# Smaller projection fills, a separate first key write, an earlier scan root and fewer dummies in a four-layer kernel

### What is the reference?

```python
# layer 0, the part between the scan and its output product
_, h = jax.lax.associative_scan(comb, (f, i), axis=1)
o = _rmsnorm(o, gn, 1e-05) * jax.nn.silu(g)
attn_out = _bitlinear(o, wo, no_)          # rmsnorm, quantize to int8 steps, ternary weights
x = x + g_msa[:, None, :] * attn_out
...
# layer 1 (dense weights, products split into bf16 high and low parts)
attn = jnp.einsum('blhd,bmhd->bhlm', q, k) * scale
attn = jax.nn.softmax(attn, axis=-1)
out = jnp.einsum('bhlm,bmhd->blhd', attn, v).reshape(B, L, D)
return out @ Wproj + bproj
...
# layer 2 (ternary weights, rows quantized before each product)
attn = jax.nn.softmax(jnp.einsum('bhqd,bhkd->bhqk', q, k) * hd ** (-0.5), axis=-1)
o = jnp.einsum('bhqk,bhkd->bhqd', attn, v).transpose(0, 2, 1, 3).reshape(B, T, D)
x = x + bitlinear(o, w_proj, b_proj)
```

### Which lines change?

The projection of the last half is issued tile by tile (`more` is the second tile of a pair), and layers 1 and 2 get step tables of their own. For the second chunk the key block of the first heads is made before the query block, its two DMA writes come first and have a semaphore of their own, and the reload of keys waits for those alone. GpSimd's passes in the scan are reordered. The dummies at the end of `attention_rows` are 12 in place of 16, and in the loop of pairs one stands behind each pair in place of one behind each unit. Some semaphores get names that other blocks use.

```diff
-QK_ORDER = (0, 2, 1, 3)
+QK_ORDERS = (0, 2, 1, 3), (2, 0, 1, 3)
...
-            for c in range(CH):
+            def weigh_gates(c):
                 gates = g.g[:, c * CT:(c + 1) * CT, :]
                 pool.tensor_tensor(gates, gates, over_tiles(gn), ALU.mult).then_inc(gate_ready.sem, 1)
+
+            weigh_gates(0)
             later.layer_1(pool)
             root(0, 0)
+            weigh_gates(1)
+            root(0, 1)
             later.layer_3(pool)
-            root(0, 1)
             root(1, 0)
             root(1, 1)
             later.layer_2(pool)
...
             sp.wait_ge(*qk_out[0].upto(32))
             sp.wait_ge(*stacks.preset.upto(2))
             stacks.load_first_keys(sp, 0)
-            write_pair(1, 0)
+            for i in (2, 0):
+                for half, (src, done) in enumerate(zip(halves, (qk_high, qk_low))):
+                    sp.wait_ge(*done.upto(4 + (1 if i == 2 else 2)))
+                    out = sp.dma_start(io["qk"][half, i, :, CW:2 * CW], src[:, 1, i, :])
+                    out.then_inc((keys_out if i == 2 else queries_out).sem, 16)
             write_pair(1, 1)
-            sp.wait_ge(*qk_out[0].upto(64))
+            sp.wait_ge(*keys_out.upto(32))
             stacks.load_first_keys(sp, 1, range(4))
...
@@ attention_rows, TensorE; ScalarE, VectorE and the scaling in layer 2 take QK_ORDERS[c] in the same way
-                for n, i in enumerate(QK_ORDER):
+                for n, i in enumerate(QK_ORDERS[c]):
                     if c:
-                        pe.wait_ge(*(qk_low if dense else scaled).upto(4 * (c - 1) + n + 1))
+                        pe.wait_ge(*(qk_low if dense else scaled).upto(4 * (c - 1) + QK_ORDERS[c - 1].index(i) + 1))
...
@@ attention_rows, ScalarE
             act.wait_ge(*qk_out[0].upto(32))
             stacks.load_first_queries(act, 0)
             act.wait_ge(*stacks.preset.upto(2))
-            act.wait_ge(*qk_out[0].upto(64))
+            act.wait_ge(*keys_out.upto(32))
             stacks.load_first_keys(act, 1, (4, 5))
...
-WARM_ROWS, WARM_FIRST, WARM_UNIT, WARM_TURN, WARM_END = 16, 12, 1, 3, 5
+WARM_ROWS, WARM_FIRST, WARM_PAIR, WARM_UNIT, WARM_TURN, WARM_END = 12, 12, 1, 1, 3, 5
...
-LAST_TILES = (("flip", 0), 2), (("flip", 1), 2), (("prod", 0), 4), (("prod", 1), 5)
+LAST_TILES = {1: ((("flip", 0), 2), (("flip", 1), 2), (("prod", 0), 3), (("more", 0), 4), (("prod", 1), 5), (("more", 1), 6)),
+              2: ((("flip", 0), 4), (("flip", 1), 4), (("prod", 0), 6), (("more", 0), 6), (("prod", 1), 6), (("more", 1), 6))}
...
-        fills[step] += [x for x, after in LAST_TILES if step == LAST_HALF + after]
+        fills[step] += [x for x, after in LAST_TILES[layer] if step == LAST_HALF + after]
...
-    ring = [x for step in range(-1, steps) for x in fills_of(step)] + [("out", NH - 1)]
+    ring = [x for step in range(-1, steps) for x in fills_of(step) if x[0] != "more"] + [("out", NH - 1)]
...
@@ attention, the SyncE queue
+            sp.wait_ge(*queries_out.upto(0))
             stacks.load_first_queries(sp, 1)
             stacks.load(sp, 1)
...
@@ attention, TensorE
             def fill(x):
 
+                if x[0] == "more":
+                    project(2 * x[1] + 1, ring_bank(("prod", x[1])))
+                    return
...
                 if x[0] == "prod":
-                    project(x[1], bank)
+                    project(2 * x[1], bank)
...
-            def project(half, bank):
+            def project(t, bank):
 
                 pe.wait_ge(*low_ready.upto(KD))
-                for t in range(2 * half, 2 * half + 2):
-                    toks, at = slice(t * P, (t + 1) * P), bank + t % 2 * D
-                    if dense:
-                        pairs = [((high, low)[l][:, k, toks], w_proj[j][:, k, :]) for k in range(KD) for j, l in ((0, 0), (0, 1), (1, 0))]
-                    else:
-                        pairs = [(high[:, k, toks], w_proj[0][:, k, :]) for k in range(KD)]
-                    mm = split_products(nc, m.ps[:, at:at + D], pairs)
-                mm.then_inc(proj_mm.sem, 1)
+                toks, at = slice(t * P, (t + 1) * P), bank + t % 2 * D
+                if dense:
+                    pairs = [((high, low)[l][:, k, toks], w_proj[j][:, k, :]) for k in range(KD) for j, l in ((0, 0), (0, 1), (1, 0))]
+                else:
+                    pairs = [(high[:, k, toks], w_proj[0][:, k, :]) for k in range(KD)]
+                mm = split_products(nc, m.ps[:, at:at + D], pairs)
+                if t % 2:
+                    mm.then_inc(proj_mm.sem, 1)
...
             for what in FIRST_FILLS:
                 if what == "pair":
                     spread(pair)
+                    keep_warm(nc, m, PV_BANK // BANK, WARM_PAIR)
                     pair += 1
                 else:
                     fill(tiles.pop(0))
                     if pair == FIRST_PAIRS:
                         warm_halves(WARM_UNIT)
-                    else:
-                        keep_warm(nc, m, PV_BANK // BANK, WARM_UNIT)
```

More of the change, by code:

```diff
@@ L1218, in hgrn_scan @@
         "chan_mm", "chan_ready", "scanned", "back_mm", "gate_ready", "normed", "var_ready", "rstd_ready")
-    quant_ready, turned, ints_ready, out_mm, out_read = S("quant_ready", "turned", "ints_ready", "out_mm", "out_read")
+    quant_ready, turned, ints_ready, out_mm, out_read = S("quant_ready", "turned", "ints_ready", "out_mm", "out_ready")
     a = Arena(m.arena)
@@ L1403, in hgrn_scan @@
     S.close(chan_mm=4 * CH, chan_ready=4 * CH, scanned=KD * CH, back_mm=CH, gate_ready=CH, normed=T, var_ready=2 * T,
-            rstd_ready=2 * CH, quant_ready=CH, turned=2 * CH, ints_ready=2 * CH, out_mm=T, out_read=T)
+            rstd_ready=2 * CH, quant_ready=CH, turned=2 * CH, ints_ready=2 * CH, out_mm=T, out_ready=T)
 def turn_chunk(nc, m, pe, src, c, rows_there, turned, read, tiles=CT):
@@ L2192, in attention_rows @@
     qk_out = S("qk_out0", "qk_out1")
+    keys_out, queries_out = S("keys_out", "queries_out")
     cols_in, = S("cols_in")
@@ L2280, in qk_scaled @@
                 for n in blocks:
-                    i, n_ = QK_ORDER[n], 4 * c + n
+                    i, n_ = QK_ORDERS[c][n], 4 * c + n
                     dve.wait_ge(*qk_mm.upto(n_ + 1))
                     if c:
-                        dve.wait_ge(*qk_low.upto(n_ - 3))
+                        dve.wait_ge(*qk_low.upto(4 * (c - 1) + QK_ORDERS[c - 1].index(i) + 1))
                     nc.vector.tensor_tensor(qf[:, i, :], m.ps[:, i * BANK:(i + 1) * BANK], dq_row[:, c % 2, :],
@@ L2442, in attention_rows @@
             qk_high=4 * CH, qk_low=4 * CH, v_mm=2 * CH, v_ready=T, dq_mm=0 if dense else CH, dq_ready=0 if dense else CH,
-            scaled=0 if dense else 4 * CH, qk_out0=32 * CH, qk_out1=32 * CH, cols_in=16 if layer == 1 else 0,
+            scaled=0 if dense else 4 * CH, qk_out0=32, qk_out1=32 * CH, keys_out=32, queries_out=32, cols_in=16 if layer == 1 else 0,
             rows_in=ROW_LOADS, film_in=16 * B)
@@ L2546, in attention @@
     w_high, = S("w_high")
-    pair_mm, pair_read, qk_out1, rows_in = S("pair_mm", "pair_read", "qk_out1", "rows_in")
-    negated, quantized = S("negated", "quantized")
+    pair_mm, pair_read, qk_out1, queries_out, rows_in = S("pair_mm", "pair_read", "qk_out1", "queries_out", "rows_in")
+    negated, quantized = S("negated", "quant_ready")
     high_pieces = [(name, WL[name][0] + at, BANK) for name in LATER for at in range(0, WL[name][1], BANK)] if layer == 1 else []
@@ L2566, in attention @@
     assert a.at <= RAW_AT + WL["proj"][0]
-    flipped, low_ready, proj_mm, proj_read = S("flipped", "low_ready", "proj_mm", "proj_read")
+    flipped, low_ready, proj_mm, proj_read = S("turned", "low_ready", "out_mm", "out_ready")
     dense = layer == 1
@@ L3018, in attention @@
             row_in0=rows_of(NH - 2), row_in1=rows_of(NH - 1), w_high=len(high_pieces),
-            flipped=KD, low_ready=KD, proj_mm=CT // 2, proj_read=CT // 2, quantized=0 if dense else 1,
+            turned=KD, low_ready=KD, out_mm=CT // 2, out_ready=CT // 2, quant_ready=0 if dense else 1,
             **{f"next_in_{n}": 16 for n in LATER if layer == 1},
```

### Where does the old version spend its time?

How to read it: one execution, slowest core, us unless ns; L and a number is a source line. 1 busy time by engine, 2 the same in 40 slices (tenths; PEclk the granted TensorE clock), 3 DMA queues, 4 the chain that set the end, 5 groups by cost and what they waited for, 6 DMA issues and landing times. The chain is left out here.

```text
span 901.0 us, 16690 instructions; the slowest of 8 cores (895.3 to 901.0 us)
## 1 busy us (share of the span) xinstructions
PE 702.4 (78%) x5176; PEld 326.6 (36%) x5190; DVE 651.5 (72%) x1337; ACT 545.1 (60%) x715; POOL 257.7 (29%) x241
## 2 busy tenths in 40 slices
PE   1224576655789999999986897999999997567887
PEld 0111333323544333333343383333333333345555
DVE  3567775877774999999555467689999983787633
ACT  4868766346744488777863533537777777355422
POOL 1121246546634005010002644400361000255343
PEclk9657688687999999999998799989999999969899
DMA  8995100040044101000004003410100000221000
GB/s 256 339 313 165 43 1 0 2 139 14 1 111 108 36 2 37 3 2 2 2 1 152 1 1 112 117 36 2 37 2 2 2 2 2 66 86 42 1 1 12
DMA packets 18468, 50.77 MB, mean 56 GB/s; under 512 B 3904, under 2 KB 10957, under 8 KB 15950
## 3 DMA queue, kind: packets, MB, share of 16 engines
q1 hardware_dynamic: 17608, 49.18, 17.8%
q10 hardware_dynamic: 776, 0.53, 0.2%
HBM read 45.16 MB, written 4.47 MB: 55 GB/s over the span
## 5 line engine op out<-in xcount | busy, mean ns | idle before, releaser
L2969 ACT ACTIVATE arena<-ps 128x1024 f32<-128x1024 f32 x256 | 247.7, 1022 | 85.3 <-PE ps L2769 84.9
L2881 DVE TENSOR_REDUCE arena<-ps 128x1 f32<-128x512 f32 x448 | 276.2, 682 | 12.4 <-PE ps L2739 10.7
L2785 PE MATMUL ps<-arena 128*32 128x256 f32 x2048 | 160.8, 394 | 3.0 <-issue 1.0
L2739 PE MATMUL ps<-arena 48*128 48x512 bf16 x480 | 152.0, 385 | 2.1 <-DVE arena L2881 0.9
L2769 PE MATMUL ps<-arena 49*128 49x512 bf16 x512 | 115.2, 385 | 4.7 <-ACT arena L2969 4.2
L2739 PEld LDWEIGHTS ps<-arena 48*128 48x128 bf16 x480 | 40.6, 93 | 126.6 <-issue 122.4
L159 PE MATMUL ps<-ones 128*128 128x512 bf16 x312 | 82.0, 403 | 0.6 <-PEq L2222 0.6
L2031 POOL TENSOR_TENSOR arena<-arena,neghalf 128x4 f32<-128x4 f32 (+1 forms) x12 | 16.9, 1408 | 216.4 <-DVE arena L1997 119.8
L2785 PEld LDWEIGHTS ps<-arena 128*32 128x32 f32 x2048 | 43.6, 108 | 71.9 <-issue 66.6
L2165 PE MATMUL ps<-arena,w 128*128 128x512 bf16 (+1 forms) x237 | 56.4, 396 | 15.8 <-DVE arena L2157 11.0
L2694 POOL TENSOR_TENSOR arena<-arena,srow 128x64 f32<-128x64 f32 x64 | 18.1, 323 | 164.9 <-PE ps L2785 164.4
(11 more groups left out here) (393 smaller groups left out, 1155.6 us busy)
## 6 DMA issues: line engine op xcount, KB each, us to landing
arena<-in_ada_w SPq DMA_DIRECT2D x6, 1536.0 KB, 20.9
arena<-in_w SPq DMA_DIRECT2D x7, 1024.0 KB, 11.6
arena<-qk SPq DMA_DIRECT2D x72, 64.0 KB, 2.2
qk<-arena SPq DMA_DIRECT2D x16, 256.0 KB, 2.6
arena<-in_cond_w SPq DMA_DIRECT2D x1, 3584.0 KB, 13.9
arena<-in_w SPq DMA_DIRECT2D x3, 768.0 KB, 8.4
arena<-in_w SPq DMA_DIRECT2D x1, 2048.0 KB, 24.5
arena<-in_ada_w SPq DMA_DIRECT2D x1, 1792.0 KB, 10.3
```

Of the source, the lines that this page charges most:

```text
L2739: return nc.tensor.matmul(m.ps[:, bank:bank + BANK], q_st[rows, s, j // 2, q * P:(q + 1) * P], k_st[rows, s, j // 2, half * BANK:(half + 1 ...
L2785: mm = nc.tensor.matmul(m.ps[32 * j:32 * j + 32, PV_BANK + cols.start:PV_BANK + cols.stop], v_st[:, h // 2 % 2, t, j, :], prob[:, step % S ...
L2881: nc.vector.tensor_reduce(maxes[:, h % 2, col, half:half + 1], m.ps[:, bank:bank + BANK], AX.X, ALU.max).then_inc(maxed.sem, 1)
L2969: nc.scalar.activation(prob[:, step % SLOTS, 2 * r:2 * r + 2, :].rearrange("p j n -> p (j n)"), m.ps[:, (2 + 2 * r) * BANK:(4 + 2 * r) * B ...
```

### How long did it take before?

| what | before |
|---|---|
| time, median of 3 runs | 904.4 us (902.65 to 904.62) |
| the profiled execution: time, span | 902.72 us, 901.0 us |
| busy: TensorE, VectorE, ScalarE, GpSimd | 702.4, 651.5, 545.1, 257.7 us |
| exponentials in the steps (L2969) | 256 of 1022 ns, idle before them 85.3 us, 84.9 of it for TensorE |
| unit maxima (L2881) | 448 of 682 ns |
| dummies (L159) | 312 of 403 ns |
| granted TensorE clock, this core | 0.907 of full speed |

### What happened to the run time?

New time over old: 0.9917, so faster.

| | before | after |
|---|---|---|
| time, median of 5 executions | 904.4 us (902.65 to 904.97) | 898.95 us (894.87 to 944.62) |
| ratio of the times | | 0.9917, 95% interval 0.9892 to 0.9942 |
| profiled execution: time, slowest core's span | 902.72, 901.0 us | 894.87, 893.4 us |

The kernel became faster. Two of the five executions after were in the chip's slower state (915.0 and 944.6 us); they stand in the median, but not in the ratio. 0.9917 x 904.4 is 896.9 us, 7.5 us less than before, and the prediction was 897.4 us.

What follows compares the result with a forecast made beforehand. The prediction asked at four places which wait ends last and summed 2.2 + 0.4 + 4.4 + 1.3 = 8.3 us. It took 7 for losses to VectorE and DMA, forecasting 897.4 us, range 893.5 to 902.5.

Steps and rivals of the forecast that it cites:

- The flips two steps later: Layer 2's attention, last half: flip transposes no longer wait 2.76 us for VectorE's quantized outputs; 2.2 us gained.
- the denser step 6: Layer 2's last half: both tile pairs land in step 6, 0.61 us each, giving back about half a microsecond.
- The start of each attention: Fewer dummies before and in the pair loop: 2.2 us gained for each layer, 4.4 us together.
- the forecast 0.85 us for the rows: Stage before each attention: 12 dummies end it 0.85 us sooner, if ScalarE's last values and key writes are sooner too.
- the discount taken off the sum: Attention starts: a small discount on the dummies' gains at rows' end and in the pair loop, leaving 2.2 us per layer.
- Layer 1's tile-wise projection: Layer 1's attention, last half: one tile a step saves about 1.2 us, less a wait; 0.4 us gained.
- the first tile's wait for VectorE: Layer 1's last half: first tile, one step after the flips, waits for VectorE's four passes, perhaps 0.8 us.
- The scan: Scan stage: reordered GpSimd passes remove 2.3 us of VectorE's wait, a later root gives part back; 1.3 us gained.
- The earlier root: Scan: VectorE waits 2.61 us for the root behind other GpSimd passes; the new order removes 2.3 us there.
- The feared case: Start of either attention: thinner dummies let the clock fall, some 10 us lost, about 907 us; slower had chance 0.09.

### Why was the prediction right in the sum and wrong in four of its terms?

**The gain of 7.5 us (ratio 0.9917, 0.9892 to 0.9942) has two halves. One is that in layer 2's last half the flip transposes no longer wait for the quantized rows; the other is what two losses left of the gain from fewer dummies.** The new step table of layer 2, put alone into the kernel before, took 3.9 us off (ratio 0.9957, 0.9937 to 0.9977); taken out alone, it left 3.3 of the 7.5 us (ratio 0.9963). That last half went from 21.5 to 17.5 us. The thinner dummies made the starts of the two attentions 5.7 us shorter, and layer 2's first half was 1.9 us shorter with them on the mean; with all dummies put back, the changed kernel took 905.55 us in one run and had no gain to show. The two losses were 2.2 us at the end of layer 1's attention and 1.1 us in the scan.

- *The flips two steps later save 2.2 us.* The mechanism was right, the size was not: 4.0 us. The forecast took the wait of 2.76 us from one core's timeline and subtracted half a microsecond for the denser step 6. That holds where the clock stayed up: two cores went from 19.6 to 17.5 us. On six of the eight cores the granted clock fell to its lower level, 1.2 GHz, behind that wait: flips of 1.94 us in place of 1.07, value products of 1.94 in place of 1.07, and a window of 4 us at a clock of 0.50. Those cores' last halves were 20.3 to 21.7 us. Without the wait the clock stayed at 1.00 and all cores took 17.5 us. The step that failed is the pricing of a wait by its own length, read on a core where the clock happened to stay up. The Trainium skill's page "TensorE: Matmul & The Clock Gate", under "HAM oscillation — how this bites in real kernels", says that a wait for data can put the array back to its slow rate, so that the work behind it starts slow; by that, the trace agrees on six cores of eight.

- *The start of each attention gets 2.2 us shorter.* It was more: the rows that end the stage before gained 0.9 and 0.6 us, the stretch to the first exponential 2.1 us in both layers, so 3.0 and 2.7 us. The forecast priced each of the five dummies at its own 0.32 us; it came to 0.42, and the discount taken off the sum did not come. In layer 1 the forecast 0.85 us for the rows was right. With 16 dummies back and the separate key write kept, layer 1's rows took 25.5 us again, as before the change, so the key write alone brought nothing there; whether 12 dummies would have gained 0.9 us without it is open, as ScalarE's values and TensorE's dummies then end within 0.1 us of each other on one core.

- *Layer 1's tile-wise projection saves another 0.4 us.* It cost 2.2 us, and ate the whole gain of 2.1 us at layer 1's start: the stage took 193.8 us in both kernels. The forecast summed TensorE's steps, 2.96 us each with two tiles, and priced the first tile's wait for VectorE at 0.8 us. That wait was 1.16 us and the last half became 0.4 us longer, but most of the loss lies behind it, as the stage ends on VectorE: 7.5 us of passes begin when the last projected tile is there, and the change moved that tile from step 5 to step 6. TensorE's last value products began 1.8 us sooner in the stage, and VectorE's passes no sooner. With the old table for layer 1 alone put back into the changed kernel, the stage took 191.6 us. The failing step is the choice of the engine that ends the stage. The timed ratio of that run, 0.9917 (0.9886 to 0.9948), is too wide to show the 2 us.

- *The scan gains 1.3 us.* It lost 1.1 us (46.1 to 47.2). The earlier root did come: on one core VectorE's gated outputs started 1.9 us earlier in the stage, and on four of the eight cores the quantizing behind them started 1.3 us earlier, just the forecast; on the other four it was 0.7 us to nothing, and why is open. But GpSimd's two passes for layer 2 moved forward too, beside VectorE's quantizing, which took 3.22 us in place of 1.14, and the weighting behind it 2.28 in place of 1.22; together 3.1 us. With those two passes held until VectorE had quantized both chunks, the times were 1.14 and 1.22 us again and the scan took 44.4 us, 2.8 less. That is 1.7 us under the kernel before, and not all of it is the order's: the kernel before had a smaller collision of its own, two short VectorE passes of 0.73 and 0.76 us that take 0.16 and 0.23 when GpSimd is quiet, 1.1 us in all. The forecast looked at who waits for a semaphore, and not at what runs beside what. The Trainium skill's page "SBUF — State Buffer", under "Who interferes with whom", says that VectorE and GpSimd share a pair of ports as an exclusive lock, taken by whoever starts first, and that `tensor_scalar` passes and `tensor_tensor` passes with both inputs in SBUF can need it, while `tensor_reduce` does not. The trace agrees: before, VectorE's weighting started 0.4 us ahead of GpSimd's pass and took 1.22 us, and GpSimd's took 3.02 in place of 2.38; after, GpSimd's pass was first and VectorE's took 2.28; VectorE's `tensor_reduce`, which lay wholly beside GpSimd's pass before, took 1.22 us, as it did with GpSimd quiet.

- *The feared case, thinner dummies that let the clock fall at the start of an attention for some 10 us.* It did not come in layer 2; the clock fell there on fewer cores than before. Layer 2's first half went from 22.5 to 19.8 us. In the three kernels with all dummies in place the clock fell there (first half over 20.5 us) on 20 of 24 cores; in the four kernels with the thinner dummies on 7 of 32. In layer 1 it was 3 of 24 against 16 of 32, mostly only 1.4 us each. On the mean of those cores this is 1.9 us less in layer 2 and 0.3 us more in layer 1. With only the pair loop's dummies put back, both layers had it on seven of eight cores. So the number of dummies alone does not decide it, and why it comes is open. It is not one long wait as in the last half: on one core of the kernel before, TensorE was recorded busy 3.73 us of the 4 us ahead of the fall, though two waits of 0.23 us for VectorE stood right at it.

So the forecast time, 897.4 us beside a measured 896.9 by the ratio, held by luck, because errors cancelled: two terms were too small (layer 2's last half by 1.8 us, the starts by 1.3 us), one gain was not in it (layer 2's first half, 1.9 us on the mean), and two terms had the wrong sign (layer 1 off by 2.6 us, the scan by 2.4 us). With these the forecast sum of 8.3 us stays at about 8.3; the forecast took 7 of it, and the slowest core gained 7.5.

### What carries over to other kernels?

A wait on TensorE costs more than its length if the clock falls behind it, so look at all cores before pricing one: the same wait cost 2.1 us on two cores (19.6 against 17.5 us) and 2.8 to 4.2 us on the others. Before moving a fill to a later step, ask which engine ends the stage and what it starts on: here 7.5 us of VectorE hung on the last projected tile, and having that tile one step sooner was worth 2.2 us, while spreading the tiles over four steps made the last half 0.4 us longer. And when a GpSimd queue is reordered, the passes that are not on the path move as well; look at which VectorE passes they will then run beside.

### What did the hardware show that was not expected?

- Four VectorE passes of 128x256 f32 took 3.22 us beside a GpSimd pass over a single partition (1x1024 f32, 2.38 us) and 1.14 us without it. A GpSimd pass on one partition was enough to hold VectorE's work on 128 up.
- Fewer dummies went with fewer falls of the clock in layer 2's first half: 7 of 32 cores with 8 in the loop and 12 at the rows' end, 20 of 24 with 13 and 16, and 7 of 8 with 13 and 12. In layer 1 it was 16 of 32, 3 of 24 and 7 of 8.
- The halved clock behind the 2.77 us wait came on six of eight cores of one execution of the kernel before, with the same program and the same wait on all.
